# One pair of key tiles per group is summed on GpSimd instead of one by one on VectorE

## What was changed

In each group GpSimd adds the weights of key tiles 11 and 12 into a buffer of its own, `pair_sum`, once both are written and VectorE has added tile 10. VectorE leaves tile 12 out, and its add for tile 11 waits for `pair_sum` and adds that. So VectorE issues 14 sums for a group where it issued 15, and the counts of `asum_done` on which others wait follow that.

```diff
+        pair_sum = A[:, 10240:11264]
...
         def sums_upto(i):
-            return (i // NKT) * 15 + max(i % NKT, 1)
+            kt = i % NKT
+            return (i // NKT) * 14 + max(kt if kt < 12 else kt - 1, 1)
...
+            for n in range(NG):
+                i = n * NKT + 11
+                pool.wait_ge(sig_done, i + 2)
+                pool.wait_ge(asum_done, n * 14 + 10)
+                pool.tensor_tensor(pair_sum, sig[i % RING], sig[(i + 1) % RING], ALU.add).then_inc(pair_done, 1)
...
-                    dve.wait_ge(sig_done, i + 1)
+                    if kt == 12:
+                        continue
+                    if kt == 11:
+                        dve.wait_ge(pair_done, n + 1)
+                    else:
+                        dve.wait_ge(sig_done, i + 1)
...
-                        dve.wait_ge(asum_done, n * 15 + kt - 1)
-                        dve.tensor_tensor(part, part, sig[i % RING], ALU.add).then_inc(asum_done, 1)
+                        dve.wait_ge(asum_done, sums_upto(i) - 1)
+                        dve.tensor_tensor(part, part, pair_sum if kt == 11 else sig[i % RING],
+                                          ALU.add).then_inc(asum_done, 1)
...
-                act.wait_ge(asum_done, 15 * (n + 1))
+                act.wait_ge(asum_done, 14 * (n + 1))
```

More of the change, by code:

```diff
@@ L169, in build_nc @@
         asum_done = sem("asum_done")
+        pair_done = sem("pair_done")
         raw_done = sem("raw_done")
```

## The computation

```python
q, k, v = (proj(Wq), proj(Wk), proj(Wv))          # 16 heads of 64, S = 2048, D = 1024
scores = jnp.einsum('bhqd,bhkd->bhqk', q, k) * SCALE
w = jax.nn.sigmoid(scores)
w = w / (w.sum(axis=-1, keepdims=True) + EPS)
out = jnp.einsum('bhqk,bhkd->bhqd', w, v)
...
x = x + attention(xn) + ffn(xn)                   # xn = layernorm(x)
```

## The kernel as it stood

| what | before |
|---|---|
| time, median of 3 runs | 2162.08 us |
| time of the profiled execution | 2162.75 us |
| its span on the slowest core (core 4) | 2161.1 us |
| spans of the 8 cores | 2155.4 to 2161.1 us |
| busy TensorE matmul, VectorE, ScalarE, GpSimd | 2125.3, 1321.7, 992.2, 36.9 us |
| chain that ended last, share of TensorE | 95% |

### Profiler output for the unedited kernel

How to read it: one execution, slowest core, us unless ns; L and a number is a source line. 1 busy time by engine, 2 the same in 40 slices (tenths; PEclk the granted TensorE clock), 3 DMA queues, 4 the chain that set the end, 5 groups by cost and what they waited for, 6 DMA issues and landing times.

```text
span 2161.1 us, 38506 instructions; the slowest of 8 cores (2155.4 to 2161.1 us)
## 1 busy us (share of the span) xinstructions
PE 2125.3 (98%) x13940; PEld 1135.6 (53%) x13940; DVE 1321.7 (61%) x1538; ACT 992.2 (46%) x1572; POOL 36.9 (2%) x19
## 2 busy tenths in 40 slices
PE   6999999999999999999999999999999999999999
PEld 3544566878786868686864333333333333333444
DVE  5410544444444444445355999999999999998322
ACT  3511114434343434334345665666666666665211
POOL 2300000000000000000000000000000000000000
PEclk9999899999999999999999999999999999999999
DMA  8241310000001000000121020101010102000222
GB/s 254 74 166 59 100 38 30 26 25 25 28 14 30 21 30 11 30 21 20 57 91 50 20 78 12 59 1 59 1 59 1 59 1 79 1 1 1 98 98 98
DMA packets 72839, 104.25 MB, mean 48 GB/s; under 512 B 3792, under 2 KB 54096, under 8 KB 70608
## 3 DMA queue, kind: packets, MB, share of 16 engines
q1 hardware_dynamic: 72656, 101.80, 14.9%
HBM read 68.24 MB, written 33.55 MB: 47 GB/s over the span
## 4 chain that ended last, share of the span: by engine, by line
PE 95%; DVE 2%; issue 1%; ACT 1%; DMA 0%; SPq 0%; DVEq 0%; ACTq 0%
PE accp L673 10%; PE denp L673 10%; PE sc L656 6%; PE sc L490 5%; PE sc L492 5%; PE sc L491 5%; PE sc L658 5%; PE sc L660 5%; PE sc L524 4%; PE sc L525 4%; PE sc L526 4%; PE sc L726 3%; PE sc L730 3%; PE sc L728 3%; PE sc L595 2%; PE sc L596 2%
## 5 line engine op out<-in xcount | busy, mean ns | idle before, releaser
L1371 ACT ACTIVATE slotC<-sc 128x1024 f32<-128x1024 f32 x256 | 250.7, 1025 | 148.6 <-PE sc L661 136.2
L940 DVE TENSOR_TENSOR slotB<-slotB 128x512 f16<-128x512 f32 x168 | 115.8, 689 | 236.6 <-ACT slotB L1280 236.0
L1118 DVE TENSOR_TENSOR slotA<-slotA,slotC 128x1024 f32<-128x1024 f32 x192 | 235.0, 1224 | 22.5 <-ACT slotC L1371 6.6
L656 PE MATMUL sc<-slotC 64*128 64x512 f16 x512 | 195.1, 381 | 1.3 <-ACT slotC L1371 0.8
L490 PE MATMUL sc<-slotA,slotB 128*128 128x512 f16 x512 | 195.3, 382 | 0.7 <-DVE slotB L933 0.7
L491 PE MATMUL sc<-slotA,slotB 128*128 128x512 f16 x512 | 195.1, 381 | 0.0
L492 PE MATMUL sc<-slotA,slotB 128*128 128x512 f16 x512 | 195.1, 381 | 0.0
L657 PE MATMUL sc<-slotC 64*128 64x512 f16 x512 | 195.1, 381 | 0.0
L659 PE MATMUL sc<-slotC 64*128 64x512 f16 x512 | 193.2, 377 | 0.0
L658 PE MATMUL sc<-slotC 64*128 64x512 f16 x512 | 193.2, 377 | 0.0
L661 PE MATMUL sc<-slotC 64*128 64x512 f16 x512 | 193.1, 377 | 0.0
(11 more groups left out here) (246 smaller groups left out, 5309.4 us busy)
## 6 DMA issues: line engine op xcount, KB each, us to landing
qk_d<-slotB SPq DMA_DIRECT2D x64, 256.0 KB, 2.7
slotC<-qk_d SPq DMA_DIRECT2D x16, 1024.0 KB, 8.7
slotB<-x SPq DMA_DIRECT2D x16, 512.0 KB, 8.4
v_d<-slotB SPq DMA_DIRECT2D x32, 256.0 KB, 2.0
slotC<-v_d SPq DMA_DIRECT2D x8, 1024.0 KB, 12.6
slotA<-x SPq DMA_DIRECT2D x16, 512.0 KB, 4.2
out<-slotA SPq DMA_DIRECT2D x15, 512.0 KB, 2.9
slotB<-w SPq DMA_DIRECT2D x9, 512.0 KB, 6.7
```

The lines of the kernel that those rows point to most:

```text
L656: pe.matmul(b[:, 0:512], k[0:64, kh], q[0:64, qh], start=True, stop=False)
L1118: dve.tensor_tensor(part, part, sig[i % RING], ALU.add).then_inc(asum_done, 1)
L1371: act.activation(sig[i % RING], ps[i % 3][:, :], AF.Sigmoid, scale=0.125).then_inc(sig_done, 1)
```

## Expected

TensorE was taken to bound the kernel almost everywhere, with VectorE behind only in the first eight groups. 4.1 us of idle plus up to 1.6 us of clock, 5.7 at most, 4.7 taken, gave 2157.4 us, range 2154.5 to 2162.0.

## Measured

The edit hardly moved the run time (-0.34%).

With the change the kernel takes 2155.49 us (median of 8 runs, 2152.89 to 2156.31) against 2162.32 us before (median of 8 runs beside them). The ratio is 0.9966, with a 95% interval of 0.9958 to 0.9975; the medians lie 6.8 us or 0.3% apart. Some executions of every kernel here are slowed by a state in which the cores of a die show a lower clock: times are medians of all runs, while ratios compare undisturbed runs alone (whose medians here lie 6.6 us apart), and rows are of cores on undisturbed dies. The profiled execution took 2155.77 us, its slowest core (core 1) 2154.2 us.

A forecast was written before the change was run, and what follows sets the result against it.

The forecast's parts named there:

- the rest of the 39 us: Later attention groups: of 39 us taken from VectorE over 32 groups, the remainder becomes VectorE idle time and brings nothing.
- The sum: First eight groups: 4.1 us of TensorE idle plus up to 1.6 us of clock, 5.7 at most, 4.7 taken.
- 4.1 us of idle TensorE: From 1240 to 1400 us: TensorE idles 1.43 + 2.67 us, waiting for the low half of the sums; nearly all goes.
- up to 1.6 us of lowered clock: Second stretch of TensorE waits: granted clock 0.98, a loss of about 0.02 x 80 = 1.6 us that could be regained.
- The term: First eight groups: the gain from TensorE's waits and lowered clock, 5.7 us at most, taken as 4.7.
- The cut from 5.7 to 4.7: Whole kernel: of a gain of at most 5.7 us the forecast takes 4.7, giving 2157.4 us.
- the 92%: VectorE's busy share from 1500 to 1600 us, taken as a level at which TensorE never idles.
- GpSimd's add was priced: Each group: GpSimd's add of the pair takes 2.38 us, like its earlier adds of the same shape.
- its place under the reciprocal: Each group: GpSimd's add starts with VectorE's 3.35 us reciprocal, so the sum should be there before VectorE asks.
- The rival, that the two engines slow each other: First eight groups: reciprocal stretches by 2.38 us, VectorE gains 1.16 us per group, 2171.4 us; slower by over 0.2%: 0.10.

## Looking back

### Why the prediction was right, and what in it was not

The cause of the gain: in the first eight groups of the attention stage VectorE, which also splits the output weights there, was slower than TensorE, and TensorE waited for the low half of the sums. VectorE took 27.17 us per group and takes 26.01 us with the change; the stage went from 837.5 to 831.0 us on every core, 6.5 us, where the medians of the kernel's time lie 6.8 us apart. Two runs show that it lies in these groups alone: with GpSimd's pair in the first eight groups alone the kernel took 2155.71 us, the full gain, and with it in the other 24 alone 2162.78 us, none. A third shows that the gain needs neither GpSimd nor a shorter chain of sums: with all sums on VectorE and instead the 1.22 us subtraction of the weight split left out, the kernel took 2156.33 us. The prediction had this cause and its place; what it had too small is the size.

Point by point:

- That the kernel was bound by TensorE, that only the first eight groups pay for VectorE, and that the rest of the 39 us taken from VectorE in 32 groups is worth nothing in time, was right, as the two runs with GpSimd's pair in some of the groups show.
- The sum was too small: 4.1 us of idle TensorE and up to 1.6 us of lowered clock on core 4, 5.7 us at most, of which 4.7 were taken. The term measured 6.5 us. The cut from 5.7 to 4.7 had no row behind it, and the 4.1 us of idle time were themselves short. The profile counts TensorE as busy until the modelled end of each matmul, 0.59 us after its start, while without a wait the next one starts 0.42 us after it. Two places on core 4 before the change, without a wait and with the longest one: the last matmul with the values, and the first of those that take the sums over partitions (start, length, us; rows between left out):

```profile
1274.90 0.59 PE L675 MATMUL accp<-slotA,slotC 128*64 128x512 f32 x1
1275.32 0.38 PE L683 MATMUL denp<-co,ones 128*64 128x512 f16 x1
...
1324.44 0.59 PE L675 MATMUL accp<-wblk,slotC 128*64 128x512 f32 x1
1327.70 0.38 PE L683 MATMUL denp<-co,ones 128*64 128x512 f16 x1 [2.67 <-DVE slotA L1103]
```

On core 4 four of these distances from start to start are longer than 0.42 or 0.43 us: 1.28, 1.34, 3.26 and 0.63 us, 4.8 us more in all. The group with the lowered clock took 30.73 us from one first matmul of the sums to the next, where the same group took 29.10 us on core 3, whose clock stayed at 1.00: 1.6 us. Together that is 6.4 us, the gain of the stage but for 0.1 us.

- The lowered clock belonged in the sum for core 4, but the kernel as a whole lost nothing by it. On core 4 TensorE was idle for 2.67 us, and soon after it started again the granted clock fell to 0.50 (the level of 1.2 GHz) for about 3 us from 1328 us; then it was back at 1.00. Core 3 idled as long and kept a clock of 1.00 from 1240 to 1500 us; it waited twice more instead, with distances of 1.27, 1.33, 3.26, 1.34 and 1.33 us, again 6.4 us more than without waits. Both stages lasted 837.5 us. While TensorE has to wait for VectorE anyway, its own slowness takes the place of idle time.
- That VectorE would fall from 75.4 to about 71.7 of 80 us, 90%, and so under the 92% at which TensorE was never seen idle, was the wrong reason for a right expectation, that the waits would go. VectorE stayed at 74.8 and 75.7 of 80 us, 94%, and TensorE did not idle: an engine that is behind goes straight on to the next piece, so what is taken from it shows as a shorter group and not as less busy time. Nor is 92% a limit: with the pair of tiles 13 and 14 on GpSimd, VectorE was busy for 94.7 of the 100 us from 1500 to 1600 and TensorE for 100.
- GpSimd's add was priced rightly, 2.36 us against 2.38, and its place under the reciprocal hid it: at the first eight reciprocals it started 0.2 to 0.7 us after each and ended before the product. Only in the very first group, which has no reciprocal, did VectorE wait for GpSimd's sum, 4.8 us, and TensorE did not wait for VectorE there. The rival, that the two engines slow each other, named the wrong operation: the reciprocal stayed at 3.35 us, and the product behind it, with two SBUF inputs, grew from 692 to 1733 ns at most, in later groups where it costs nothing. When the pair was moved to tiles 13 and 14, so that GpSimd's add fell under VectorE's product and adds, the stage took 835.5 us, the kernel 2160.47 us, and most of the gain was gone. The Trainium skill ("Perfetto Trace Analysis", section "Optimizing Scalar/DVE Operations") warns that offloading between VectorE and GpSimd might not help because they share a read port. Both outcomes are in this case: 0.9966 with the add beside an operation that reads PSUM, 0.999 (0.9979 to 1.0) with it beside operations that read SBUF twice.

### What to carry to other kernels

Where two engines keep pace with each other, compare the period of each, by the start times of an instruction that comes once per group, and not their busy shares: 94% busy was too slow before and fast enough after. Take work from the second engine only in the groups where it is behind; eight of 32 carried the whole gain here. Before adding up idle time from the rows, take the distance from start to start across a wait: the rows gave 4.1 us where the starts gave 4.8. Work moved to GpSimd cost VectorE nothing here under an operation that reads PSUM, as long as it ended ahead of the next one that reads two SBUF operands.

### What the runs showed of the hardware that was not expected

A VectorE operation with two SBUF inputs that meets a running GpSimd add ends only after it: 0.69 us became up to 1.73 us in the change, and 1.22 us became 3.20 us in the group shown with the pair of tiles 13 and 14. There GpSimd paid too: its add took 2.90 us where it was begun during a VectorE add, and 3.28 us at the longest, against 2.36 beside the reciprocal. The reciprocal of a PSUM tile took 3.35 or 3.36 us in every run, with GpSimd's add beside it or not.
